# A gated cross-attention and expert block: two output products moved behind the second k unit and the first v tile

## What was changed

In `STEPS`, the list of an ordinary slot, the step ("o", 2) stands behind ("k", 1) in place of ahead of ("p", 0), and ("o", 3) stands between the two v tiles in place of behind ("e", 2). The step ("wo", 0), the splitting of the next output weights, stands behind ("o", 3) as before, and so also between the v tiles. `ROWS_STEPS` is made from `STEPS` and changes with it; `PREP_STEPS` and `FIRST_STEPS` stay. No instruction is added or taken away.

```diff
         STEPS = [("wv", 0), ("norm", 0), ("s", 0), ("e", 0), ("s", 1), ("e", 1), ("o", 0), ("k", 0),
-                 ("s", 2), ("o", 1), ("s", 3), ("o", 2), ("p", 0), ("p", 1), ("p", 2), ("p", 3), ("t", 0), ("k", 1),
-                 ("e", 2), ("o", 3), ("t", 1), ("wo", 0), ("v", 0), ("v", 1), ("e", 3), ("t", 2),
+                 ("s", 2), ("o", 1), ("s", 3), ("p", 0), ("p", 1), ("p", 2), ("p", 3), ("t", 0), ("k", 1), ("o", 2),
+                 ("e", 2), ("t", 1), ("v", 0), ("o", 3), ("wo", 0), ("v", 1), ("e", 3), ("t", 2),
                  ("pv", 0), ("p", 4), ("pv", 1), ("t", 3), ("p", 5), ("pv", 2), ("p", 6), ("pv", 3), ("p", 7),
```

## The program it belongs to

```python
def _L0_xattn_ref(inputs_q, inputs_kv, Wq, Wk, Wv, Wo):
    q = (inputs_q @ Wq).reshape(b, sq, H, HD) * (1.0 / np.sqrt(HD))
    k = (inputs_kv @ Wk).reshape(b, skv, H, HD)
    v = (inputs_kv @ Wv).reshape(b, skv, H, HD)
    scores = jnp.einsum('bqhd,bkhd->bhqk', q, k)
    attn = jax.nn.softmax(scores, axis=-1)
    ctx = jnp.einsum('bhqk,bkhd->bqhd', attn, v).reshape(b, sq, H * HD)
    return ctx @ Wo
...
x = x + jnp.tanh(g_xattn[0]) * _L0_xattn_ref(_layernorm(x, axis=-1), ctx_2048, ...)
x = x + jnp.tanh(g_ffn[0]) * _L0_ffn_ref(_layernorm(x, axis=-1), ...)
```

## The kernel as it stood

| what | value |
|---|---|
| median of the runs | 2291.12 us |
| profiled execution: own time, beside its span | 2290.77 us (lowest of the three), 2290.7 us |
| TensorE matmul (PE) busy | 2100.6 us, 92% |
| TensorE weight load (PEld) busy | 1767.4 us, 77% |
| VectorE (DVE) busy | 1456.3 us, 64% |
| ScalarE (ACT) busy | 1099.6 us, 48% |
| GpSimd (POOL) busy | 760.4 us, 33% |

### Profiler output for the unedited kernel

How to read it: one execution, slowest core, us unless ns; L and a number is a source line. 1 busy time by engine, 2 the same in 40 slices (tenths; PEclk the granted TensorE clock), 3 DMA queues, 4 the chain that set the end, 5 groups by cost and what they waited for, 6 DMA issues and landing times. The chain is left out here.

```text
span 2290.7 us, 34240 instructions
## 1 busy us (share of the span) xinstructions
PE 2100.6 (92%) x10638; PEld 1767.4 (77%) x10639; DVE 1456.3 (64%) x2108; ACT 1099.6 (48%) x1992; POOL 760.4 (33%) x573
## 2 busy tenths in 40 slices
PE   6999999989999999899999999999999985579990
PEld 5888888867888888778888887888888864557770
DVE  4676666775677776666676667777666664653334
ACT  3555555554555555554555555555555543423330
POOL 1333333323333333233333333333333322422215
PEclk9999999999999999999999999999999995569995
DMA  3444444545444445443444444454444444623328
GB/s 124 108 114 111 110 114 116 144 118 148 109 111 112 110 110 147 110 132 96 112 119 116 115 116 133 110 147 111 110 113 116 116 98 148 227 64 101 105 97 302
DMA packets 179755, 281.74 MB, mean 123 GB/s; under 512 B 23688, under 2 KB 105608, under 8 KB 179664
## 3 DMA queue, kind: packets, MB, share of 16 engines
q1 hardware_dynamic: 170720, 253.60, 42.5%
q0 software_dynamic: 6832, 22.81, 3.2%
q10 hardware_dynamic: 2112, 4.19, 0.6%
HBM read 123.49 MB, written 22.81 MB: 64 GB/s over the span
## 5 line engine op out<-in xcount | busy, mean ns | idle before, releaser
L354 POOL TENSOR_TENSOR pT_lo<-moved,pT_hi 128x512 fp32r<-128x512 f32 x256 | 330.4, 1302 | 714.3 <-ACT pT_hi L386 658.6
L415 ACT ACTIVATE probs<-ps_scores,neg_max 128x1024 f32<-128x1024 f32 x256 | 285.7, 1116 | 161.8 <-DVE neg_max L491 134.6
L491 DVE TENSOR_REDUCE neg_max<-ps_scores 128x1 f32<-128x1024 f32 x256 | 313.2, 1224 | 39.1 <-PE ps_scores L23 28.5
L498 DVE STREAM_TRANSPOSE blocks<-probs 128x1024 f32<-128x1024 f32 x256 | 316.2, 1236 | 0.0
L386 ACT ACTIVATE pT_hi<-moved 128x512 fp32r<-128x512 f32 x512 | 282.1, 625 | 48.7 <-DMA moved<-blocks 44.7
L21 PE MATMUL ps_proj<-wvp_hi,ctxT_hi 128*128 128x256 f32 x1024 | 290.6, 284 | 4.9 <-DVE kT_lo L469 2.6
L23 PE MATMUL ps_proj<-wvp_hi,ctxT_lo 128*128 128x256 f32 x1024 | 290.5, 284 | 0.0
L22 PE MATMUL ps_proj<-wvp_lo,ctxT_hi 128*128 128x256 f32 x1024 | 290.2, 283 | 0.0
L386 ACT ACTIVATE kT_hi<-ps_proj 128x512 fp32r<-128x512 f32 x128 | 76.5, 598 | 306.1 <-PE ps_proj L23 306.0
L469 DVE TENSOR_TENSOR v_lo<-ps_proj,v_hi 128x256 fp32r<-128x256 f32 x256 | 106.2, 415 | 176.6 <-ACT v_hi L386 175.9
L21 PE MATMUL ps_scores<-kT_hi,qT_hi 128*128 128x512 f32 x512 | 203.1, 397 | 15.6 <-issue 10.3
(11 more groups left out here) (174 smaller groups left out, 4247.4 us busy)
## 6 DMA issues: line engine op xcount, KB each, us to landing
moved<-blocks SPq DMA_DIRECT2D x1024, 128.0 KB, 2.4
wqk_raw<-in_L_xattn_Wq_dram SPq DMA_DIRECT2D x64, 256.0 KB, 2.8
wqk_raw<-in_L_xattn_Wk_dram SPq DMA_DIRECT2D x64, 256.0 KB, 3.1
wv_raw<-in_L_xattn_Wv_dram SPq DMA_DIRECT2D x32, 512.0 KB, 4.7
wo_raw<-in_L_xattn_Wo_dram SPq DMA_DIRECT2D x64, 256.0 KB, 2.6
y_rows<-e_y SPq DMA_DIRECT2D x39, 256.0 KB, 2.8
w_raw<-_ffn_expert_gate_up_dram SPq DMA_DIRECT2D x32, 256.0 KB, 3.1
ctx_raw<-in_ctx_dram SPq DMA_DIRECT2D x4, 1024.0 KB, 5.5
```

The costliest lines, as they stand in the source:

```text
L354: nc.gpsimd.tensor_tensor(out, whole, high.bitcast(F32), ALU.subtract).then_inc(ready, 1)
L415: nc.scalar.activation(probs[:, i % 2], ps_scores[i % 2][:], ACT.Exp, bias=neg_max[:, ring, i:i + 1], accum_out=row_sum[:, ring, i:i + 1]) ...
L491: nc.vector.tensor_reduce(neg_max[:, ring, i:i + 1], ps_scores[i % 2][:], AX_X, ALU.max, negate=True).then_inc(max_ready, 1)
L498: nc.vector.transpose(blocks[:, :, i].rearrange("p c k j -> p k c j"), probs[:, i % 2].rearrange("p (k c j) -> p k c j", c=NB, j=BLK)).the ...
```

## A guess before measuring

TensorE was taken to set the end of ordinary slots, other engines mattering only where it waits for them. Removing 13 us of waits and adding 28 us gave net +15 us: 2306 us, range 2290 to 2317.

## Timing with the edit

Change in run time: +1.1%.

The kernel after takes 2317.9 us (median of four runs, 2314.74 to 2325.23) beside 2293.32 us for the kernel before in the same comparison (2290.77 to 2295.78). The ratio is 1.011, with a 95% interval of 1.0097 to 1.0123: slower by 1.1%, or 24.6 us by the medians. The profiled execution took 2314.74 us by its own time.

The account below looks back on a forecast made before the run.

Parts of the forecast that it names:

- The wait of the third product goes: On TensorE, the third output product no longer waits for VectorE's addition: 0.22 us a slot, about 13 us gained.
- The fourth product gets a longer wait in its place: On TensorE, the fourth product waits 0.33 us for the third addition, plus 0.13 for its load: 28 us lost in all.
- The members of VectorE's chain are the same and only their order changes: On VectorE, the reordered work fills the same time, so the third addition ends at about 801.25 in the slot shown.
- About 60 slots alike: Across ordinary slots, the shorter wait traded for a longer one costs net 0.24 us each, 15 us in all.
- Slots that prepare a batch keep their cost: Slots that prepare a batch keep their order and so add nothing to the forecast.
- The strongest way to the other side: VectorE's chain closes 0.3 us sooner or additions land just in time: about 2279 us; faster by over 0.2% had chance 0.14.

## Looking back

### Why the prediction missed: right in direction, too small by the slots in which GpSimd holds VectorE

The prediction was 2306 us, 15 us slower, with a range up to 2317; measured were 2317.9 us, 24.6 us slower. The range is missed by 0.9 us, and two of the four runs lie in it; the sum behind it is further off than that, as the steps below show.

Transposed probabilities come by DMA in blocks; ScalarE makes the high halves of their eight parts (pT parts), VectorE and GpSimd the low halves, in the stretch in question two parts each: VectorE's pair and GpSimd's pair. "Quiet" are the 41 ordinary slots in which VectorE's pair took its usual 1.28 us; in the other 17 it was stretched. The main cause of the outcome: the fourth output product waits on TensorE for VectorE's addition of the third, and that addition had been moved behind a chain on VectorE (row maximum, two pT parts, transpose, low part of k). With the third product alone put back in its old place the kernel took 2291.8 us, ratio 0.9996 to before: the whole loss is gone. Of the 22.3 us by which the traced span grew, 15.0 lie in the 17 stretched slots, 3.3 in the 41 quiet ones and 4.1 in the last two. The 17 are those in which late blocks let GpSimd's pair run into VectorE's and stretch this chain; with GpSimd's pair held back the kernel took 2295.2 us.

- *The wait of the third product goes.* Right. In ordinary slots it lost 0.22 us before and nothing after.
- *The fourth product gets a longer wait in its place, 0.46 us.* Right in kind. In the 41 quiet slots it lost 0.36 us, and the slot grew by 0.10 us in place of the 0.24 that were forecast; that is 3 us and not 10 in these slots. The term was too large, as the third addition ended 0.14 us sooner behind the start of the last row maximum than summed up (782.04 - 777.23 = 4.81 us, where 796.30 to about 801.25 would be 4.95). The chain had not been filled with work before: it held a wait of 0.12 us for ScalarE's high part of k, which was gone now that k came earlier. TensorE's stretch from k to the fourth product's turn took 4.83 us where 4.86 were summed up, so that the product came 0.23 us late and not 0.33.
- *The members of VectorE's chain are the same and only their order changes, so the chain takes in all slots what it took in one.* This is the step that failed; the sum had nothing for it. A member's duration depends on what GpSimd does at the time. The third addition used to lie between the row maximum and the pT parts; with it gone, the pT parts begin 0.66 us sooner, and in 17 slots, in which the transposed blocks came late, they begin while GpSimd's pT parts still run. There VectorE's pair took 1.44 to 3.18 us in place of 1.28, and the fourth product lost 0.5 to 2.3 us. These 17 slots carry 15.0 of the 22.3 us. Shown by a run: with GpSimd's pair held behind VectorE's, which adds a wait and takes nothing off VectorE, one pair in place of 17 was longer than usual (1.62 us) and the kernel took 2295.2 us, 1.0023 of before, though the blocks came as late as ever. With VectorE's parts put behind the third addition it took 2294.91 us.
- *About 60 slots alike.* The last two slots have no projections to fill a wait. There the third addition stood behind the pT parts with nothing for TensorE to do meanwhile; it waited 4.75 and 7.09 us for it, and the two slots took 4.1 us more. This too was at nothing in the sum. With the old order in these slots alone the two took 41.0 us again in place of 45.2.
- *Slots that prepare a batch keep their cost.* Right: 131.3 us for the three beside 132.5.
- *The strongest way to the other side, 2279 us: the chain closes 0.3 us sooner as k ends earlier, or the additions land just in time.* The chain did close sooner, for the reason given, but by 0.14 us. Even with VectorE's two pT parts taken out of the chain, so that it waited for the high part of k, the fourth product still lost 0.25 us, about what the third had lost before (0.22).

That 15 of the 24.6 us were forecast is in part luck: the mechanism it was summed up from, one longer wait for one shorter in every slot, gave about 5 us (3.3 in the 41 quiet slots and an estimated 0.10 in each of the other 17), not 15. The rest came from the stretched pairs and the last two slots.

What stays open: why the blocks come late in just these slots (the high parts start over 4.7 us into 15 of the 58 slots before and 16 after, 12 of them the same). Nothing was run on that. Very late blocks also cost time by themselves: in the run with the third product put back, one slot for whose blocks ScalarE waited 6.4 us took 32.2 us.

### What to carry to other kernels

Where a list of steps is the order of all engines at once, moving a step for TensorE's sake moves its partner on VectorE too; follow the new chain up to the next thing that TensorE waits for, and ask of every slot kind, the last ones above all, what fills that wait. A row's duration is worth only what its neighbours leave it: before moving an instruction that reads SBUF twice on VectorE to another time, look at what GpSimd does at that time, in the slots with late data and not in the typical one. An instruction that looks idle in its place can be a spacer; here the third addition kept two engines apart for 0.66 us. And a total of waits is no measure of the loss, even where the numbers match: here the waits for the addition fell from 14.7 to 11.4 us in the 41 quiet slots, which grew by 3.3 us.

### What the runs showed of the hardware

- VectorE's pT parts (a subtraction of two SBUF operands) and GpSimd's (the same) do not run side by side. In the 11 stretched slots in which GpSimd's pair ended at most 1.2 us after VectorE's began, VectorE's pair was longer than 1.28 us by that overlap less 0.13 us: overlaps of 0.30, 0.82, 0.99 and 1.12 us gave 0.16, 0.69, 0.86 and 0.99 us more. That is what it would be if VectorE stood still for GpSimd's instruction and then worked at its own pace. With longer overlaps both suffer: GpSimd's pair took 2.99 us in place of 2.55 (3.42 in one slot), VectorE's up to 3.18. The Trainium skill, "SBUF — State Buffer", section "Who interferes with whom", has it that a VectorE instruction with two SBUF inputs contends with a GpSimd instruction that reads SBUF. The traces agree: VectorE's pair took 1.28 us apart from GpSimd's, 2.14 us with 0.99 us of overlap.
- Instructions of VectorE with an operand in PSUM were not touched by the same GpSimd instructions: the addition took 0.74 us while GpSimd's pair ran (189.93 before), the row maximum 1.23 us (777.23 after, with GpSimd's pair from 775.89 to 778.44). In the two traces all 122 additions and 206 row maxima that overlap GpSimd's pT parts by over 0.3 us took at most 0.75 and 1.23 us, the same as the others.
- A wait of TensorE for a weight load costs more than the wait. In the 58 ordinary slots of the kernels before and after, the three matmuls behind it took 0.80 to 0.82 us in place of 0.68, whether the product was 0.10 or 2.1 us late; so a product that has to start 0.09 us late loses 0.22 us.
